# Order of the steps, table loads and two small operations in the local-attention stage of an eight-core transformer kernel

### Which function is being tuned?

```python
for i in range(DEPTH):                       # DEPTH = 6
    x = attn_layer(shift_tokens(x), Wqkv[i], q_scale[i], k_scale[i], Wo[i]) + x
    x = ffn_layer(shift_tokens(x), ln_g[i], ln_b[i], W1[i], b1[i], W2[i], b2[i]) + x
# attn_layer: q, k, v = x @ Wqkv; q = l2norm(q) * qs; k = l2norm(k) * ksc; rotary on both;
#   softmax of q.k * 8 over this window of 32 and the one before it; times v; @ Wo
# l2norm(t) = t / maximum(norm(t), 1e-12)
# ffn_layer: xn = layernorm(x); a, gate = split(xn @ W1 + b1); (a * gelu(gate)) @ W2 + b2
```

### Which lines change?

- TensorE transposes the rows of the unit after next (`transpose_x(next + 1)`) before the last scores of a step, and ScalarE shifts them (`shift_x`) at the end of the step, where both stood at the head of the following step.
- ScalarE's tables are loaded by instructions written out, in the local stage and in the mixture of experts. The gelu table takes the place of a gelu of one column; the exp table stands behind the copies of the last heads, and `exp(next, 0)` is moved behind it.
- The clamp of the sum of squares and the first guess of the root, `tensor_scalar` before, become `scalar_tensor_tensor` with a constant tile as second operand.
- GpSimd's `add_bias` is cut into `set_bias`, ahead of the joins, and `add_mid`, right behind `ln_power`.

```diff
@@ -518,14 +518,18 @@
     def _(act):
+        act.preload_act_table_set("sigmoid_and_others")
         act.wait_ge(route_out, 1)
         act.activation(prob[:].rearrange("p t e -> p (t e)"), ROUTER[:, 0:TILES * E], ACT.Sigmoid).then_inc(routed, 1)
+        act.preload_act_table_set("gelu_and_others")
         for c in range(E):
...
             act.activation(hT[:, c, :], HB[c % 4][:, 0:WINDOW], ACT.Gelu).then_inc(read_by_act, 1)
+        act.preload_act_table_set("silu_and_others")
         for c in range(HS):
...
             act.activation(gT[:, c, :], HB[c][:, 0:WINDOW], ACT.Silu).then_inc(read_by_act, 1)
+        act.preload_act_table_set("exp_and_others")
         after.scalar(act)
...
@@ -901,9 +905,10 @@
     mv = sbuf("mv", [P, 2, 2])
-    first_use = sbuf("first_use", [P, WHOLES[-1]])
     lnr = sbuf("lnr", [P, 2, 2])
     minus_half = sbuf("minus_half", [P, 1])
+    floor = sbuf("floor", [P, HEADS])
+    magic = sbuf("magic", [P, HEADS], I32)
     xn = sbuf("xn", [P, D])
...
@@ -978,6 +983,8 @@
         pool.memset(minus_half[:], -0.5).then_inc(setup_done, 1)
+        pool.memset(floor[:], -1e-24).then_inc(setup_done, 1)
+        pool.memset(magic[:], 0x5F3759DF - (1 << 30)).then_inc(setup_done, 1)
 
...
@@ -1161,7 +1168,6 @@
             if keys(next):
-                transpose_x(next)
                 project_qk(next, 0)
...
@@ -1200,12 +1206,15 @@
                 down(this, 2)
+            if keys(next + 1):
+                transpose_x(next + 1)
             if whole(next):
...
         pe.wait_ge(band_ready, 1)
+        transpose_x(0)
         for s in range(-1, len(UNITS)):
...
@@ -1282,10 +1291,6 @@
 
-        def load_gelu(n):
-
-            act.activation(first_use[:, WHOLES[n]:WHOLES[n] + 1], valid[:, 0:1], ACT.Gelu)
-
         def gelu(j):
...
@@ -1295,8 +1300,6 @@
         def step(this, next):
-            if keys(next):
-                shift_x(next)
             if both_blocks(this):
...
@@ -1316,7 +1319,7 @@
             if whole(this):
-                load_gelu(this)
+                act.preload_act_table_set("gelu_and_others")
             if keys(next):
...
@@ -1326,14 +1329,19 @@
                 gelu(this)
-            if both_blocks(next):
-                exp(next, 0)
             if whole(next):
...
                 copy_head(next, 3)
+            if keys(next + 1):
+                shift_x(next + 1)
+            if whole(this):
+                act.preload_act_table_set("exp_and_others")
+            if both_blocks(next):
+                exp(next, 0)
 
         act.wait_ge(small_loaded, 16 * N_SMALL)
-        act.wait_ge(setup_done, 5)
+        act.wait_ge(setup_done, 7)
+        shift_x(0)
         for s in range(-1, len(UNITS)):
...
@@ -1366,7 +1374,7 @@
                 dve.wait_ge(root_step, base + 2)
-                dve.tensor_scalar(minus_a, minus_a, -1.0, -1e-24, ALU.mult, ALU.min).then_inc(root_step, 1)
+                dve.scalar_tensor_tensor(minus_a, minus_a, -1.0, floor[:], ALU.mult, ALU.min).then_inc(root_step, 1)
 
...
@@ -1380,8 +1388,7 @@
             if k == 0:
-                ins = dve.tensor_scalar(y.bitcast(I32), minus_a.bitcast(I32), -0.5, float(0x5F3759DF - (1 << 30)),
-                                        ALU.mult, ALU.add)
+                ins = dve.scalar_tensor_tensor(y.bitcast(I32), minus_a.bitcast(I32), -0.5, magic[:], ALU.mult, ALU.add)
             elif k in (1, 4):
...
@@ -1509,7 +1516,7 @@
 
-        dve.wait_ge(setup_done, 5)
+        dve.wait_ge(setup_done, 7)
         dve.wait_ge(small_loaded, 16 * N_SMALL)
...
@@ -1548,11 +1555,13 @@
 
-        def add_bias(i):
+        def set_bias(i):
             layer, t = UNITS[i][0:2]
...
                 .then_inc(bias_ready, 1)
+
+        def add_mid(i):
             pool.wait_ge(bias_ready, WHOLES[i] + 1)
...
@@ -1566,6 +1575,8 @@
                 normalise_probs(this, g)
+            if whole(this):
+                set_bias(this)
             if keys(next):
...
@@ -1576,13 +1587,12 @@
                 ln_power(this)
+                add_mid(this)
             if whole(next):
...
                 tables(next + 1)
-            if whole(this):
-                add_bias(this)
 
...
```

### Where does the old version spend its time?

The page is one execution under the profiler, slowest core; times in us unless marked ns, Lnnn a source line. Parts: engine busy times, 40 slices in busy tenths (PEclk is TensorE's granted clock), DMA queues, the critical chain, the costliest instruction groups (busy, mean ns, idle before and its releaser), DMA issues.

```text
span 494.6 us, 9616 instructions; the slowest of 8 cores (483.2 to 494.6 us)
## 1 busy us (share of the span) xinstructions
PE 371.4 (75%) x3608; PEld 261.8 (53%) x3608; DVE 303.0 (61%) x825; ACT 234.7 (47%) x449; POOL 196.1 (40%) x226
## 2 busy tenths in 40 slices
PE   1985993993759696876797879796779696977574
PEld 0874582682235564643465556564456465654463
DVE  2485463744839485638684949484958485939402
ACT  1241622440336565444555656466556645655431
POOL 0033000243526364525453646363636463636211
PEclk9987597897658889697797979789988979989857
DMA  5264597000020105010100050106010601020100
GB/s 168 55 168 122 165 245 238 6 1 1 0 64 1 44 1 172 1 28 2 42 26 19 4 200 1 44 2 219 2 42 3 220 1 44 1 66 1 43 3 8
DMA packets 19481, 30.63 MB, mean 62 GB/s; under 512 B 6624, under 2 KB 13931, under 8 KB 18667
## 3 DMA queue, kind: packets, MB, share of 16 engines
q1 hardware_dynamic: 19435, 30.01, 20.5%
HBM read 22.04 MB, written 0.10 MB: 45 GB/s over the span
## 4 chain that ended last, share of the span: by engine, by line
issue 32%; POOL 25%; PE 13%; DVE 5%; ACT 0%; POOLq 0%; DVEq 0%; ACTq 0%
POOL heads L1535 12%; POOL heads L1543 5%; PE bank L1074 5%; POOL probs L1549 4%; PE bank L1142 2%; PE bank L1055 2%; POOL lnr L1564 1%; PE bank L1149 1%; PE bank L1157 1%; DVE row_top L1402 1%; DVE probs L1408 1%; PE bank L1069 1%; DVE rowsum L1412 1%; DVE xn L1431 1%; PE bank L1134 1%
## 5 line engine op out<-in xcount | busy, mean ns | idle before, releaser
L1037 PE MATMUL bank<-wqkv,xs 128*128 128x512 f32 x108 | 76.4, 825 | 14.1 <-ACT xs L1243 11.8
L1535 POOL TENSOR_TENSOR heads<-kept,turned 128x512 f32<-128x512 f32 x54 | 68.1, 1272 | 27.3 <-DVE turned L1357 27.3
L1543 POOL TENSOR_TENSOR heads<-heads,factor 128x512 f32<-128x512 f32 x54 | 55.2, 1044 | 57.8 <-DVE factor L1394 57.8
L1549 POOL TENSOR_TENSOR probs<-probs,rowinv 128x512 f32<-128x512 f32 x22 | 22.6, 1043 | 86.6 <-DVE rowinv L1415 86.6
L1248 ACT ACTIVATE squares<-bank 128x512 f32<-128x512 f32 x54 | 32.0, 598 | 36.4 <-PE bank L1037 36.4
L1402 DVE TENSOR_REDUCE row_top<-bank 128x8 f32<-128x512 f32 x22 | 15.2, 692 | 54.1 <-PE bank L1074 54.1
L1351 DVE TENSOR_TENSOR kept<-bank,cos_l 128x512 f32<-128x512 f32 x54 | 37.0, 686 | 15.5 <-ACT squares L1248 15.5
L1037 PEld LDWEIGHTS bank<-wqkv,xs 128*128 128x128 f32 x108 | 23.4, 252 | 34.9 <-ACT xs L1243 15.4
L1055 PE MATMUL bank<-ident,heads 128*128 128x128 f32 x216 | 33.9, 293 | 5.1 <-POOL heads L1543 4.8
L1357 DVE TENSOR_TENSOR turned<-bank,sin_l 128x512 f32<-128x512 f32 x54 | 36.8, 681 | 0.0
L1043 PE MATMUL bank<-wqkv,xs 128*128 128x512 f32 x56 | 31.9, 654 | 6.1 <-DVE turned L1357 6.1
(11 more groups left out here) (191 smaller groups left out, 782.1 us busy)
## 6 DMA issues: line engine op xcount, KB each, us to landing
wqkv<-in_L_ffn_Wqkv SPq DMA_DIRECT2D x6, 1536.0 KB, 7.8
v_win<-v_raw SPq DMA_DIRECT2D x21, 256.0 KB, 3.1
v_win<-v_raw SPq DMA_DIRECT2D x18, 128.0 KB, 3.0
w<-in_L_ffn_W SPq DMA_DIRECT2D x6, 341.0 KB, 8.0
w_ew<-in_L_ffn_ew SPq DMA_DIRECT2D x2, 512.0 KB, 4.9
w<-in_L_ffn_W SPq DMA_DIRECT2D x2, 384.0 KB
s_wk<-in_L_xattn_W_K SPq DMA_DIRECT2D x1, 512.0 KB, 8.5
s_wq<-in_L_xattn_W_Q SPq DMA_DIRECT2D x1, 512.0 KB, 9.2
```

Source lines behind the costliest of these rows:

```text
L1037: pe.matmul(QK[p % 2][:], xs[:, 0:P], wqkv[:, layer % 2, first:first + 512], start=True, stop=True).then_inc(qk_out, 1)
L1535: pool.tensor_tensor(heads[:, p, :], kept[:, p, :], turned[:, p, :], ALU.add).then_inc(joined, 1)
L1543: pool.tensor_tensor(h, h, r, ALU.mult).then_inc(normed, 1)
L1549: pool.tensor_tensor(p, p, r, ALU.mult).then_inc(probs_done, 1)
```

### What were the times without the change?

| | before |
|---|---|
| median of 3 runs | 494.74 us (490.44 to 497.52) |
| profiled execution, its own time | 496.39 us |
| its span on the slowest core | 494.6 us (the eight: 483.2 to 494.6) |
| granted TensorE clock, slowest core | 0.843 of full speed |
| local stage | from about 115 us to the end |

### What was predicted before the run?

No engine is full in the local stage; a ring from last scores through softmax, attention, projection, normalising and copies to the next scores bounds a step. Terms of 14, 8, 5, 5 and 2 us take 34 off 494.74: 461 us, range 448 to 480.

### What happened to the run time?

Faster: a run takes 3.0% less time than it did.

| | before | after |
|---|---|---|
| median, 4 runs each | 494.32 us (490.44 to 497.52) | 478.44 us (476.65 to 478.91) |
| ratio after to before | | 0.9697, interval 0.9633 to 0.9762 |
| profiled execution, its own time | 496.39 us | 478.00 us |
| span of its slowest core | 494.6 us | 476.2 us |
| granted TensorE clock, that core | 0.843 | 0.833 |

The change takes 15.9 us off; 33.7 us were forecast.

What follows compares the result with a forecast made beforehand.

Steps and rivals of the forecast that it cites:

- Exp and its table load behind the copies: Local-stage steps whose next unit has two groups: copies first remove TensorE's wait before the scores, 1.8 us in eight steps, 14 us.
- the clock holding there: Projections behind the removed gap before the scores: TensorE's clock mostly holds, 1 us in eight steps, 8 us.
- Transposing and shifting x a step ahead: Head of each local-stage step: early x removes 0.84 us of idle TensorE, counted as 0.4 us in 13 steps, 5 us.
- the ring: Local-stage loop bounding a step: last scores, softmax, attention, last projection, normalising, head transposes, ScalarE's copies, next scores; no size.
- Clamp and guess in another form: VectorE's root in the second half: clamp and guess seem to wait for GpSimd; 0.4 us in 12 steps, 5 us.
- The mixture's table loads: ScalarE's table loads in the mixture of experts: written out, they give 2 us.
- The strongest way to the other side: Last layers: transpose waits for unit n - 2's new rows, 2 us back in eight steps, clock falls; about 492 us.

### Why 15.9 us came where 33.7 us were forecast

The main cause of the gain is that exp and its table load left the place ahead of the last head copies: a step whose next unit has two groups of scores went from 24.3 to 22.7 us at full clock, 13 us in 8 such steps, and without the early x TensorE's clock held as well. The main cause of the shortfall is that transposing x early, forecast to gain 5 us, cost 7.3 us through TensorE's clock, 12.3 of the 17.8 us that were missing. A gain of 7 us forecast for the new form of two small operations and for table loads in the mixture didn't come either. Taken in turn:

**Exp and its table load behind the copies (forecast 14 us) and the clock holding there (forecast 8 us).** The mechanism was right. In a step whose next unit has two groups of scores, TensorE waited 2.29 us for copies that stood behind a 1.28 us table load and an exp of 0.63 us. With only that order put back into the changed kernel, a step at full clock takes 24.3 us instead of 22.7 us, 1.6 us in each of 8 steps; the whole kernel took 485.42 us, 6.5 us more than a kernel equal to the changed one but for the bias sum, and not 13; its median core was at low clock for 42 us only. In the kernel that has all of the change but the early x, the gain over before is 25.5 us (497.0 to 471.5 us), against the 22 us of these two terms, and TensorE's time at low clock (1.2 instead of 2.4 GHz) in the local stage fell from 66 to 28 us on the median core. That the 25.5 us come from this order and the clock behind it is concluded by exclusion: the form of the small operations, the mixture's loads and the bias sum measured nothing, and the gelu table loaded without a gelu of one column was not run by itself. In the change as made, the second of the two terms failed: there the median core is at low clock for 65 us (59 us in a repeat), nearly as before. The step "without the gap the clock should mostly hold" looked only at the gap that went, not at the one that came.

**Transposing and shifting x a step ahead (forecast 5 us gained, measured 7.3 us lost).** This is the step of the forecast that failed by sign. It took the 0.84 us of idle TensorE at each step's head as partly on the ring. It is not: with x late, steps at full clock are exactly as long, 22.7 us with two groups and 22.4 us with one, and the probabilities arrive 3.50 us after the row maximum begins in either order. They come from VectorE, ScalarE and GpSimd. So TensorE, done earlier with two projections, only waited longer afterwards: 26.9 us in all ahead of the transposes of the probabilities, where it was 9.9 us before the change and is 12.1 us with x late. The idle time in the waits for x, for the probabilities and ahead of the scores is nearly the same with x late and early, 34.9 and 36.0 us. In pieces of 0.69, 0.95 and 0.35 us a step the clock mostly stayed up; with 1.64 us of it in one place the clock fell behind it in many steps, and the third projection then took 1.92 instead of 1.02 us. Steps stretch from 22.7 to between 23.6 and 26.4 us; the first figure, 0.9 us more, is the projection's own delay. Same chip, three kernels: x early 478.77 us, x late 471.49 us, x early with that wait filled by 12 products that nobody reads 467.68 us. The filled kernel is at low clock for 14 us on the median core. That it is TensorE's idle time there that costs, and not the order itself, is shown by the last of them: it has the early x and is the fastest.

The Trainium skill ("TensorE: Matmul & The Clock Gate", "What's actually happening") says that TensorE's clock is throttled by default and released by activity. The trace agrees: more work in the wait meant a granted clock of 1.00 in steps that had 0.86 and 0.93 without it.

**Clamp and guess in another form (forecast 5 us, measured nothing).** The diagnosis held, that they wait for GpSimd; the step that failed is that the new form wouldn't. The clamp took 793 ns before and 736 ns after; with `tensor_scalar` put back into the changed kernel, 710 ns. In the changed kernel's timeline a clamp starts at 316.76 us and ends at 317.51 us, 0.03 us behind the end of the join beside it (316.21 + 1.27 us):

```profile
316.21 1.27 POOL L1542 TENSOR_TENSOR heads<-kept,turned 128x512 f32<-128x512 f32 x1 [0.23 <-DVE turned L1365]
316.76 0.75 DVE L1377 SCALAR_TENSOR_TENSOR factor<-factor,floor 128x16 f32<-128x16 f32 x1
```

So did all 198 clamps of that profile that began beside a running join, within 0.03 to 0.04 us. With the joins cut into four instructions each, the clamp's mean fell to 379 ns, which shows that the wait lasts until the running GpSimd instruction ends. The Trainium skill ("SBUF — State Buffer", "Who interferes with whom") says that VectorE and GpSimd share a port pair, held for a whole instruction, and that a VectorE instruction with two SBUF inputs contends with a GpSimd instruction that reads SBUF, just as `tensor_scalar` in its two-port mode does. By that rule the constant tile in SBUF put a second input in the place of the two-port mode, and the trace agrees with 736 ns. What an operand in PSUM would do was not tried.

**The mixture's table loads (forecast 2 us, measured nothing).** The automatic loads already stood ahead of the waits: before the change the sigmoid's load ran from 52.50 to 53.78 us and the sigmoid waited for TensorE until 54.00 us; the gelu load ran at 54.20 us and the gelu began at 55.50 us, after the change at 54.12 and 55.42 us. The first unit's row maximum, the first mark behind all these loads, comes at 145.1 us before and 145.8 us after. The places of the automatic loads could be read in the trace beforehand.

**The bias sum earlier** had no term, and the total shows none: with it put back the kernel took 478.93 us, on another chip than the 478.77 us of the changed kernel. One-group steps at full clock went from 22.4 to 22.8 us, in at most four steps.

**The strongest way to the other side** was to be a new gap in TensorE's order that brings the clock down. The clock did fall in a new gap, but in another place than named: not at the wait for the new rows, which costs 0.45 us in the late layers, but at the wait for the probabilities, and for 7.3 us, not for all of the gain. On the chip where all three ran, 25.5 us without the early x less its 7.3 us is 18.2 us for the change as made; the first measurement, on other runs, gave 15.9 us. What fraction of the clock loss in the changed kernel falls to each of its waits is open.

### What carries over to other kernels?

An engine that gets its input earlier than its next partner can answer only moves its idle time: before moving work ahead, read which engine ends the wait after it. On TensorE the place of that idle time matters as well: the same sum of idle time cost clock here when most of it lay in one wait and less when it was spread over three. When a step's length varies at equal work, set its length beside its granted clock first. And before rewriting a small operation that waits on a neighbour engine, compare its end with the ends of the neighbour's instructions, and ask whether the new form takes the same path to memory.

### What did the runs show of the hardware?

- With one wait of 1.64 us of TensorE in a step of about 23 us, its granted clock fell in many steps (59 us at low clock on the median core); with nearly the same idle time a step spread over 0.69, 0.95 and 0.35 us it was 28 us, and with 1.5 us of bf16 products of no use in the wait 14 us, the kernel 11.1 us faster.
- Time at low clock costs by its place: a step behind a two-group unit took 23.6 us where the third projection ran at low clock (1.92 us), and 22.7 us, as at full clock, where the first two did (2.77 us).
- Small VectorE operations on [128, 16] tiles in SBUF take 0.17 us beside an idle GpSimd and, beside a running GpSimd join, until 0.03 to 0.04 us behind its end, in the tensor-scalar form, in the form with two tensors and in a plain product. The plain product beside GpSimd's power of a single column wasn't held up (0.17 us). A reduction of 512 columns (0.68 us) and a tensor-scalar operation on a single column (0.15 us) beside a running join weren't held up.
- One 128x512 GpSimd addition takes 1.27 us; as four of 128 columns it takes 1.82 us.
